# Turning two blended GRU outputs back to rows: sums on VectorE, or sums accumulated on TensorE

## The diff under test

The three VectorE operations that form the sum go, with their semaphore. Instead `turn_rows` accumulates four products per 128 x 128 block in PSUM: both candidates times the identity, and both blend terms times half the identity. The semaphore of the turned rows now guards `nt` and `df`, and GpSimd fills one more constant at the start.

```diff
@@ constants, GpSimd
         pool.wait_ge(s_fill, 2)
+        pool.tensor_scalar(m["hident"][:, :], m["ident"][:, :], 0.5, None, ALU.mult)
         pool.memset(m["before"][0:HALF, HALF:P], 0.0)
@@ attention, VectorE
             if part == 0:
                 dve.wait_ge(s_nt, nth(k, j))
+                if k:
+                    dve.wait_ge(s_tr, k)
                 ch.mark(dve.tensor_tensor(df[:, j, 0:n], h_of(k), nt[:, j, 0:n], ALU.subtract))
...
-        def collect(k, part):
-
-            n = width(k)
-            if part == 0:
-                ch.mark(dve.tensor_tensor(total[:, 0:n], nt[:, 0, 0:n], nt[:, 1, 0:n], ALU.add))
-            elif part == 1:
-                dve.wait_ge(s_ee, nth(k, 1))
-                ch.mark(dve.tensor_tensor(both[:, 0:n], df[:, 0, 0:n], df[:, 1, 0:n], ALU.add))
-            else:
-                if k:
-                    dve.wait_ge(s_tr, k)
-                ch.wait()
-                dve.scalar_tensor_tensor(oT[:, 0:n], both[:, 0:n], 0.5, total[:, 0:n], ALU.mult, ALU.add)\
-                    .then_inc(s_o, 1)
...
                     blend(k, 1, 1)
-                    yield
-                    collect(k, 0)
-                    yield
-                    collect(k, 1)
-                    yield
-                    collect(k, 2)
                     yield
@@ attention, ScalarE
             act.wait_ge(s_nn, nth(k, j))
             if k:
-                act.wait_ge(s_o, k)
+                act.wait_ge(s_tr, k)
             act.activation(nt[:, j, 0:n], nn[:, j, 0:n], ACT.Tanh, bias=bias(j, 2)).then_inc(s_nt, 1)
@@ attention, TensorE
         def turn_rows(k):
-            pe.wait_ge(s_o, k + 1)
+            pe.wait_ge(s_ee, nth(k, 1))
...
             for i in range(batches[k][1]):
-                last = pe.transpose(psN[:, i * P:(i + 1) * P], oT[:, i * P:(i + 1) * P], m["ident"][:, :])
+                at = slice(i * P, (i + 1) * P)
+                pe.matmul(psN[:, at], nt[:, 0, at], m["ident"][:, :], start=True, stop=False)
+                pe.matmul(psN[:, at], nt[:, 1, at], m["ident"][:, :], start=False, stop=False)
+                pe.matmul(psN[:, at], df[:, 0, at], m["hident"][:, :], start=False, stop=False)
+                last = pe.matmul(psN[:, at], df[:, 1, at], m["hident"][:, :], start=False, stop=True)
             last.then_inc(s_tr, 1)
```

More of the change, by code:

```diff
@@ L144, in build @@
         m["identb"] = sb("identb", [P, P], BF16)
+        m["hident"] = sb("hident", [P, P], F32)
         m["offdiag"] = sb("offdiag", [P, P], BF16)
@@ L1223, in attention @@
     df = place(2, WIDE)
-    both = place(WIDE)
-    total = place(WIDE)
-    oT = place(WIDE)
     st = place(BATCH, 6)
@@ L1246, in attention @@
     names = ("s_ns", "s_nsc", "s_r", "s_z", "s_in", "s_hn", "s_gr", "s_gz", "s_hnb", "s_na", "s_nn", "s_nt", "s_ee",
-             "s_o", "s_tr", "s_fin", "s_var", "s_root", "s_shift", "s_rows")
+             "s_tr", "s_fin", "s_var", "s_root", "s_shift", "s_rows")
     (s_ns, s_nsc, s_r, s_z, s_in, s_hn, s_gr, s_gz, s_hnb, s_na, s_nn, s_nt, s_ee,
-     s_o, s_tr, s_fin, s_var, s_root, s_shift, s_rows) = (sem(n + "4", ctx) for n in names)
+     s_tr, s_fin, s_var, s_root, s_shift, s_rows) = (sem(n + "4", ctx) for n in names)
     block = ctx.enter_context(nc.Block())
```

## The program it belongs to

```python
def _gru_cell(x, hstate, Wih, Whh, bih, bhh):
    ...
    r = sigmoid(ir + hr)
    z = sigmoid(iz + hz)
    n = tanh(inn + r * hn)
    return (1.0 - z) * n + z * hstate

edge_output = _gru_cell(node_support, h, edge_Wih, edge_Whh, edge_bih, edge_bhh)
...                       # edge_support: attention of three heads over the edges
node_output = _gru_cell(edge_support, h, node_Wih, node_Whh, node_bih, node_bhh)
return de[:, None] * edge_output + dn[:, None] * node_output
...
x = layernorm(x + ...)    # de and dn are both the diagonal of adj
```

## Where the time went without the edit

| what | value |
|---|---|
| time before, median of 3 | 887.79 us (887.77 to 888.69) |
| the profiled execution's own time, and its span | 887.42 us, 885.7 us |
| busy share of the span: PE, DVE, ACT, POOL | 72%, 80%, 54%, 59% |
| `turn_rows` of one batch of four (L1752) | 4 instructions |
| sums for one batch of four (L1433, L1436, L1441) | 3 instructions, means 689, 685 and 683 ns at 512 columns |
| GpSimd product of 128x128 f32 by a value per partition (L345) | 786 ns mean |
| last gather issued on GpSimd | by 800 us |

### Its profile

How to read it: one execution, slowest core, us unless ns; L and a number is a source line. 1 busy time by engine, 2 the same in 40 slices (tenths; PEclk the granted TensorE clock), 3 DMA queues, 4 the chain that set the end, 5 groups by cost and what they waited for, 6 DMA issues and landing times. The chain is left out here.

```text
span 885.7 us, 14757 instructions
## 1 busy us (share of the span) xinstructions
PE 641.4 (72%) x3863; PEld 529.0 (60%) x3863; DVE 708.5 (80%) x2248; ACT 475.2 (54%) x1028; POOL 522.8 (59%) x630
## 2 busy tenths in 40 slices
PE   1487778777687877778764676527998859989973
PEld 1476778777687866777664574315665445555552
DVE  4999999999999999999980973036689478887874
ACT  3767576675766667676650110014565446655653
POOL 2477777676777767677776410177777777750000
PEclk9996655556755566655565655858999969999997
DMA  4546455463545546454511460122222222220001
GB/s 189 194 137 221 138 200 178 162 214 132 214 151 187 186 155 220 130 209 155 182 36 31 133 94 5 7 55 53 50 53 52 49 61 47 55 53 1 13 14 34
DMA packets 37218, 98.48 MB, mean 111 GB/s; under 512 B 11047, under 2 KB 27712, under 8 KB 33075
## 3 DMA queue, kind: packets, MB, share of 16 engines
q1 hardware_dynamic: 26322, 75.68, 25.0%
q0 software_dynamic: 10848, 22.24, 11.2%
HBM read 93.65 MB, written 4.25 MB: 111 GB/s over the span
## 5 line engine op out<-in xcount | busy, mean ns | idle before, releaser
L1288 POOL DMA_INDIRECT maskT<-node_table,idx_all x160 | 164.1, 1026 | 83.0 <-issue 44.8
L357 POOL DMA_INDIRECT G<-in_x,idx x160 | 157.9, 987 | 75.2 <-DVE idx L440 35.4
L570 PE MATMUL psT<-identb,sg 128*128 128x128 bf16 x1024 | 122.6, 300 | 90.9 <-ACT sg L517 90.9
L570 PEld LDWEIGHTS psT<-identb,sg 128*128 128x128 bf16 x1024 | 101.5, 139 | 104.3 <-issue 102.1
L387 DVE FIND_INDEX8 pos<-pay,A 128x8 uint32<-128x1024 f32 x128 | 155.8, 1218 | 0.0
L528 ACT ACTIVATE maskT<-psT 128x1024 bf16 (+1 forms) x128 | 129.9, 1015 | 12.7 <-PE psT L570 12.6
L517 ACT ACTIVATE sg<-A 128x1024 bf16<-128x1024 f32 x128 | 134.0, 1047 | 0.0
L345 POOL TENSOR_SCALAR S<-iota,rec,wt 128x128 f32<-128x128 f32 x160 | 124.6, 786 | 0.0
L1688 PE MATMUL psS<-maskT 128*128 128x256 f32 x384 | 99.7, 413 | 20.3 <-DVE maskT L1396 20.3
L1688 PEld LDWEIGHTS psS<-maskT 128*128 128x128 f32 x384 | 76.1, 205 | 33.8 <-DVE maskT L1396 23.1
L597 PE MATMUL psY<-S,G 128*128 128x128 f32 x320 | 78.9, 433 | 16.5 <-POOL S L345 10.7
(11 more groups left out here) (217 smaller groups left out, 1280.1 us busy)
## 6 DMA issues: line engine op xcount, KB each, us to landing
A<-in_adj SPq DMA_DIRECT2D x32, 2048.0 KB, 8.8
G<-in_x,idx POOLq DMA_INDIRECT x160, 6.6
maskT<-node_table,idx_all POOLq DMA_INDIRECT x160, 2.7
xt<-in_x SPq DMA_DIRECT2D x32, 64.0 KB, 8.5
H<-in_x SPq DMA_DIRECT2D x8, 256.0 KB, 3.4
node_table<-H SPq DMA_DIRECT2D x8, 256.0 KB, 7.3
out<-H SPq DMA_DIRECT2D x7, 256.0 KB, 2.3
out<-H SPq DMA_DIRECT2D x2, 128.0 KB, 1.8
```

Source lines behind the costliest of these rows:

```text
L357: pool.indirect_dma_start(G[:, 1 - b, c, :], None, x_d[:, :], bass.IndirectOffsetOnAxis(ap=idx[:, 1 - b, c:c + 1], axis=0))\
L570: last = pe.transpose(psT[:, g % 2, j * P:(j + 1) * P], sg[:, g % 2, j * P:(j + 1) * P], m["identb"][:, :])
L1288: pool.indirect_dma_start(G[:, t % GB, c, :], None, padded_d[:, :], bass.IndirectOffsetOnAxis(ap=e["idx"][:, t, c:c + 1], axis=0))\
```

## Forecast, written ahead of the run

TensorE and VectorE were taken to set the last stage's pace together. Four full-stride batches (12 us), the run-out (1.6 and about 0.5 us) and the constant (0.8 us or less) summed to 15 us; slightly reduced, 901.5 us, between 894 and 909.

## Measured

The edit cost 1.3% of the run time.

The changed kernel takes 900.07 us (median of 4, 897.11 to 901.16) against 888.24 us before (median of 4): a ratio of 1.0127, with a 95% interval of 1.0101 to 1.0154. It is slower by 11.8 us, and the interval lies clear of 1. The profiled execution has a span of 899.4 us, 13.7 us more than before.

A forecast was written before the change was run, and what follows sets the result against it.

The forecast's parts named there:

- The sums give back little in full stride: Last stage, step before the turn: removing 2.06 us of VectorE work per batch of four gives back only about 0.7 us.
- The forecast's strongest rival: Last stage: products fit TensorE's 3.5 us idle per period, VectorE sets the pace, 880 us; chance of any faster result 0.06.
- The turn costs TensorE 3.2 to 4.2 us more: At the turn: 4 instructions become 32, priced at 3.8 to 4.8 us, so TensorE's work grows by 3.2 to 4.2 us.
- the forecast's upper price of 0.15 us: At the turn: products priced by the transpose, 0.60 us for 4 instructions, making 4.8 us for 32.
- VectorE waits for the turn, with everything behind it: Behind the turn: VectorE's L1450 waits the added 3.2 to 4.2 us, softmax and next psS behind it in order.
- Net 3.0 us in each of four batches: Last stage in full stride: about 3.7 - 0.7 = 3.0 us lost per batch of four, 12 us over four batches.
- The two batches turned before VectorE's one long wait for GpSimd: Last stage: their delay is absorbed in VectorE's 11.8 us wait for GpSimd's power, so they do not pay.
- The last batch of four pays 1.6 us, the two small ones 0.5 us together: Run-out: last batch of four loses 3.7 - 2.1 = 1.6 us; the two small batches lose about 0.5 us together.
- The constant costs 0.8 us or less: The extra constant adds 0.8 us or less to the total.
- Waits for ScalarE shrink: Shrinking waits for ScalarE take a little, not sized separately, off the 15 us sum.

## Afterwards

### Why the prediction was right

The main cause: turning the rows by four accumulated float32 products takes 3.57 us of TensorE per batch of four, where four transposes took 0.43 us, and VectorE, whose instructions stand in a fixed order, waits 3.67 us for the turned rows with the softmax of the step behind them. Alone, with the sums kept, these products made the kernel 18.5 us slower (905.69 against 887.19 us). Taking the three sums from VectorE, with one transpose per block left in the turn, made it 8.9 us faster (878.26 us). The change does both, and what it adds outweighs what it saves: 900.07 against 888.24 us, where 901.5 us had been forecast, within 894 to 909 us.

- *The sums give back little in full stride, because TensorE waits only 0.68 us for VectorE there.* Right. VectorE lost 2.06 us of work per batch, and the period of four steps fell by 0.9 us (31.6 to 30.65 us) with the sums alone taken away. The forecast's strongest rival, 2 us back in each of four batches with the products hidden in TensorE's 3.5 us of idle time per period, fails on both counts: 0.9 us came back, and the idle time hid products only where VectorE didn't wait for them.
- *The turn costs TensorE 3.2 to 4.2 us more.* Just below the lower edge: 3.57 - 0.43 = 3.1 us. A product's instruction comes every 0.11 us (3.57 us for 32), and so does a transpose's (0.43 us for 4); the forecast's upper price of 0.15 us came from dividing 0.60 us, a row that runs on past the start of the next instruction (777.15 + 0.60 us, while the next starts at 777.58). The Trainium skill (Perfetto Trace Analysis, Transposes) asks to do logical transposes as transposes and not as standard matmuls. The traces agree: a float32 product of 128 x 128 is two instructions, 0.22 us, and a transpose is one, 0.11 us.
- *VectorE waits for the turn, with everything behind it.* Right, and this is more than half of the cost in the full periods. With products of the same length moved behind the release of the rows, the period grew by 0.8 us; ahead of it, by 3.1 us. The next psS already waited 1.05 us for VectorE before the change, so VectorE's wait went on to it.
- *Net 3.0 us in each of four batches.* Mis-sized: 2.2 us (31.6 to 33.8 us), which is 3.1 less 0.9. Four of them make 9 us, not 12 us (in the profiles 7.1 us, because a lower clock slowed one stretch of the kernel before).
- *The two batches turned before VectorE's one long wait for GpSimd, 11.8 us, don't pay.* Nearly right. From the first to the fourth batch's support products, in which these two turns lie, the changed kernel lost 0.9 us, where two batches in full stride would have lost 4.4 us; the long wait stayed, at 12.0 us.
- *The last batch of four pays 1.6 us, the two small ones 0.5 us together.* The first was 1.2 us. The second was mis-sized: the end grew by 2.2 us. The last turn began after TensorE had been idle for 2.95 us, and over its 16 instructions the granted clock was 0.57 in the mean, mostly the lower of the two levels, 1.2 and 2.4 GHz. From the start of its first product to that of its last 3.07 us passed (886.42 to 889.49 us), where it was 1.66 us at full clock in the other small batch. The forecast had no term for that. What lowered the clock is open: the kernel before made its last turn after 4.15 us of idle time at a granted clock of 1.00.
- *The constant costs 0.8 us or less.* Right, as far as it can be seen: it took GpSimd 0.56 us, and the first load of the matrix went out at 4.84 instead of 4.25 us.
- *Waits for ScalarE shrink, and a little was taken off the sum for them.* VectorE's waits for ScalarE in the last stage fell from 16.1 to 14.9 us; what that is worth by itself no run shows.

That the total came out within 1.4 us is partly luck. The path and the signs were right, but the full stride was put 3 us too high, the end 1.7 us too low, and the changed kernel's profile has 2.3 us ahead of the first turn, for most of which there was no term.

What is left open: the GRUs' first support products in the profiled executions began 2.3 us later after the change, of which the constant explains 0.6 us. The kernel with the products behind the release has no such constant and also began them 1.7 us later, and the one with the sums alone taken away has it and began them 0.6 us earlier. So these earlier stages differ by so much from run to run, and I don't count it to the change. The mean clock of 0.95 in one stretch of the kernel before took 1.7 us from the difference of the profiles; whether it does so in every run can't be told from them.

### What to carry to other kernels

Moving sums into TensorE's accumulation wasn't free here, although a transposing product was there anyway: each transpose of one instruction became four products of two. Count the instructions of the new form, and look at which in-order engine waits for the result: the same 3.1 us of extra products cost 3.1 us per batch ahead of the hand-over and 0.8 us behind it in the full periods. Taking work off an engine gave back about what another engine had been waiting for it: 2.06 us less on VectorE gave 0.9 us, where TensorE had waited 0.68 us.

### What the runs showed of the hardware

For 128 columns a float32 product's instruction keeps the pace of a transpose's, one every 0.11 us at full clock, so that a row's own duration (0.60 us for four in line, 0.39 us for two) overstates the price of one in a longer train. The forecast had priced a train by such rows, at 0.12 to 0.15 us; price it by the distance of starts.
